# Preparing the Strassen-style blocks of Wo in small pieces inside the loop and reading them back from DRAM

## What was changed

Wo now comes in four chunks of the columns of its quarters' rows as they lie in DRAM, 512 wide. During the seven loop steps from the second on, four pieces (128x512) are prepared in each step: GpSimd makes the difference if the block has one, ScalarE the high part, VectorE the low part, and both are stored to a DRAM tensor `wo_dram`, 28 pieces in all. Three of the 14 finished tiles (1 MB each) are loaded to the staging area while the loop goes on, the other eleven at its end, each as soon as the weights that lie there are dead. The homes of the blocks change accordingly, the loads of y and x for the first two pairs move, and the shared tile `s24` becomes two tiles, `s2` and `s4`, so that the four sums of a pair no longer wait for one another's reader. The first-pair products wait for `wo_loaded` in place of `wo_split`. Not shown below: in the stretch behind the last step, all `turned`, `wo_high` and `wo_low` calls are taken out, and a few `gather`, `left_low` and `correction` calls change places.

```diff
         xt_rows = xt[:].rearrange("p b k n -> p b (k n)")
-        HALF = KD // 2
-        piece_at = place["stage"]
-        raw = [stage[:, n].rearrange("p k n -> p (k n)") for n in range(NS)]
-        raw.append(over("raw_last", [P, HALF * BANK], place["wkv_hi"])[:])
+        BLOCK = HALF * BANK * 4
         home = {
-            Y11_W11: (place["wkd_hi"], place["wkd_lo"]),
-            S1_T1: (place["w_hi0"], place["w_hi0"] + 8192),
-            S2_T2: (place["w_lo0"], place["w_lo0"] + 8192),
-            S4_W22: (place["w_hi1"], place["w_hi1"] + 8192),
-            S3_T3: (place["w_lo1"], place["w_lo1"] + 8192),
-            Y12_W21: (piece_at + 8192, piece_at + 2 * 8192),
-            Y22_T4: (piece_at, place["wkv_hi"]),
+            Y11_W11: (place["stage"], place["stage"] + BLOCK),
+            S1_T1: (place["stage"] + 2 * BLOCK, place["wkd_hi"]),
+            S2_T2: (place["wkd_lo"], place["wkv_hi"]),
+            S4_W22: (place["w_hi0"], place["w_hi0"] + BLOCK),
+            S3_T3: (place["w_lo0"], place["w_lo0"] + BLOCK),
+            Y12_W21: (place["w_hi1"], place["w_hi1"] + BLOCK),
+            Y22_T4: (place["w_lo1"], place["w_lo1"] + BLOCK),
         }
         wo_hi = [over(f"wo_hi{n}", [P, HALF, BANK], home[n][0], F32R) for n in range(PRODUCTS)]
         wo_lo = [over(f"wo_lo{n}", [P, HALF, BANK], home[n][1], F32R) for n in range(PRODUCTS)]
 
-        y_in = [over("y_in0", [P, 2, 2, BANK], place["xt"]), over("y_in1", [P, 2, 2, BANK], place["xin"])]
-        x_res = [over("x_res0", [P, 2, 2, BANK], place["rot"]), over("x_res1", [P, 2, 2, BANK], place["probs"])]
+        wo_raw = [over(f"wo_raw{r}", [P, 4, BANK], place["stage"] + r * BLOCK) for r in range(2)]
+        wo_cut_hi = [over(f"wo_cut_hi{r}", [P, BANK], place["stage"] + 2 * BLOCK + 2 * r * BANK * 4, F32R)
+                     for r in range(2)]
+        wo_cut_lo = [over(f"wo_cut_lo{r}", [P, BANK], place["stage"] + 2 * BLOCK + (2 * r + 1) * BANK * 4, F32R)
+                     for r in range(2)]
+
+        y_in = [over("y_in0", [P, 2, 2, BANK], place["xt"]), over("y_in1", [P, 2, 2, BANK], place["rot"])]
+        x_res = [over("x_res0", [P, 2, 2, BANK], place["xin"]), over("x_res1", [P, 2, 2, BANK], place["probs"])]
         s3 = over("s3", [P, BANK], place["ckv"])
-        s24 = over("s24", [P, BANK], place["ckvt_lo"])
+        s2 = over("s2", [P, BANK], place["ckvt_lo"])
+        s4 = over("s4", [P, BANK], place["modul"])
...
+        CHORE_STEPS = [Seq(0, 1)] + [Seq(half, par) for half in range(1, 4) for par in range(2)]
...
+        CUTS = (Y11_W11, S4_W22, Y12_W21, S1_T1, S3_T3, S2_T2, Y22_T4)
+        W11, W12, W21, W22 = range(4)
+        CUT_OF = {Y11_W11: W11, S4_W22: W22, Y12_W21: W21, S1_T1: W11, S3_T3: W12, S2_T2: W22, Y22_T4: W21}
+        N_CUTS = HALF * PRODUCTS
+        PER_STEP = 4
+        CHORES = N_CUTS // PER_STEP
+
+        def cut(u):
+
+            chunk, k = divmod(u, PRODUCTS)
+            return chunk, k, CUTS[k]
+
+        def cut_source(u):
+            chunk, _, n = cut(u)
+            return wo_raw[chunk % 2][:, CUT_OF[n], :]
...
-            def step(s):
+            def load_raw(chunk):
+
+                if chunk < 2:
+                    sp.wait_ge(w_split, N_EARLY)
+                else:
+                    sp.wait_ge(wo_split, PRODUCTS * (chunk - 1))
+                for q in range(4):
+                    sp.dma_start(wo_raw[chunk % 2][:, q, :],
+                                 wo_t[q, :, chunk * BANK:(chunk + 1) * BANK]).then_inc(raw_loaded[chunk % 2], 16)
+
+            def store_cut(u):
+                if u < N_CUTS:
+                    chunk, k, n = cut(u)
+                    sp.wait_ge(wo_split, u + 1)
+                    for part, src in ((0, wo_cut_hi), (1, wo_cut_lo)):
+                        sp.dma_start(wo_dram[n, part, :, chunk * BANK:(chunk + 1) * BANK], src[u % 2][:].bitcast(F32)
+                                     ).then_inc(wo_stored[u % 2], 16)
+                    if k == PRODUCTS - 1 and chunk + 2 < HALF:
+                        load_raw(chunk + 2)
+
+            def step(s, chore=CHORES):
                 far = s.next().next()
+                store_cut(chore * PER_STEP)
                 load_x(far.next())
+                store_cut(chore * PER_STEP + 1)
                 store_stat(far)
                 load_stat(far)
+                store_cut(chore * PER_STEP + 2)
                 load_xt(far)
                 store_y(s.prev().prev())
+                store_cut(chore * PER_STEP + 3)
...
+            def load_block(n, part):
+                dst = (wo_hi, wo_lo)[part][n]
+                sp.dma_start(dst[:].rearrange("p k n -> p (k n)").bitcast(F32), wo_dram[n, part]).then_inc(wo_loaded[n], 16)
...
+            load_raw(0)
+            load_raw(1)
+            for chore, s in enumerate(CHORE_STEPS):
+                step(s, chore)
+            for r in range(2):
+                sp.wait_ge(wo_stored[r], 16 * N_CUTS)
+            load_block(Y11_W11, 0)
+            load_block(Y11_W11, 1)
+            load_block(S1_T1, 0)
+            with sp.Fori(4, B // 2 - 2) as half:
                 for par in range(2):
                     step(Seq(half, par))
...
+            def load_y_early(p):
+                for q in range(2):
+                    sp.wait_ge(y_stored[q], 16 * (p + 1))
+                sp.dma_start(y_in[p][:].rearrange("p a c n -> p a (c n)"),
+                             y_dram[2 * p * P:2 * (p + 1) * P, :].rearrange("(a p) n -> p a n", a=2)
+                             ).then_inc(y_loaded[p], 16)
+
+            first, second = Pair(0, 0), Pair(0, 1)
             sp.wait_ge(h_ready, 2 * B)
-            load_first = [Pair(0, 0), Pair(0, 1)]
-            sp.dma_start(y_in[0][:].rearrange("p a c n -> p a (c n)"),
-                         y_dram[0:2 * P, :].rearrange("(a p) n -> p a n", a=2)).then_inc(y_loaded[0], 16)
+            load_y_early(0)
             sp.wait_ge(bn_done, 2 * B)
             sp.wait_ge(h_split, 2 * B)
-            sp.dma_start(y_in[1][:].rearrange("p a c n -> p a (c n)"),
-                         y_dram[2 * P:4 * P, :].rearrange("(a p) n -> p a n", a=2)).then_inc(y_loaded[1], 16)
+            load_residual(first)
+            sp.wait_ge(ckv_done, B)
+            load_block(S1_T1, 1)
+            load_block(S2_T2, 0)
             store_y(LAST.prev().prev())
             sp.wait_ge(kv_done, B)
-            sp.dma_start(raw[3], wo_t[2]).then_inc(raw_loaded[3], 16)
-            sp.wait_ge(wo_split, 2)
-            sp.wait_ge(t_ready, 2)
-            sp.dma_start(raw[1], wo_t[1]).then_inc(raw_loaded[4], 16)
+            load_block(S2_T2, 1)
+            sp.wait_ge(q_done, QC * (B - 1) + 1)
+            for n in (S4_W22, S3_T3):
+                for part in range(2):
+                    load_block(n, part)
+            sp.wait_ge(q_done, QC * B)
+            load_block(Y12_W21, 0)
             sp.wait_ge(qt_done, QC * B)
-            load_residual(load_first[0])
+            load_y_early(1)
+            load_block(Y12_W21, 1)
             store_y(LAST.prev())
+            for part in range(2):
+                load_block(Y22_T4, part)
             sp.wait_ge(pt_done, HK * B)
-            load_residual(load_first[1])
+            load_residual(second)
             store_y(LAST)
...
+            def prepare_cut(u):
+
+                if u >= N_CUTS:
+                    return
+                chunk, k, n = cut(u)
+                q = wo_raw[chunk % 2]
+                w11, w12, w21, w22 = (q[:, i, :] for i in range(4))
+                sources = {S1_T1: (w12, w11), S3_T3: (w22, w12), S2_T2: (w22, w11), Y22_T4: (w21, w22)}
+                if n in sources:
+                    if n == S1_T1:
+                        pool.wait_ge(raw_loaded[chunk % 2], 64 * (chunk // 2 + 1))
+
+                    pool.wait_ge(wo_split, chunk * PRODUCTS + 3)
+                    wait(pool, t_ready, chunk * 4 + k - 3)
+                    pool.tensor_tensor(q[:, CUT_OF[n], :], *sources[n], ALU.subtract).then_inc(t_ready, 1)
+
+            def step(s, chore=CHORES):
                 ahead, a = s.next(), s.prev()
+                prepare_cut(chore * PER_STEP)
                 normalize_probs(a.prev(), 3)
                 centre(ahead)
                 scale(ahead)
+                prepare_cut(chore * PER_STEP + 1)
                 normalize_probs(a, 0)
                 normalize_probs(a, 1)
                 pick(ahead.next())
+                prepare_cut(chore * PER_STEP + 2)
                 normalize_probs(a, 2)
                 h_low(ahead, 0)
                 h_low(ahead, 1)
+                prepare_cut(chore * PER_STEP + 3)
...
-            def turned(dst, a, b):
-                pool.tensor_tensor(dst, a, b, ALU.subtract).then_inc(t_ready, 1)
...
-
-            @of_existing
-            def middle_sum(p):
-                y = y_in[p.par]
                 pool.wait_ge(s_ready, p.after(4, 2))
-
```

(156 more changed lines are left out.)

4 lines of the change are left out of this document (removed).

## The program it belongs to

```python
def layer(x, t_emb, W_ada, b_ada, Wq, Wkd, Wku, Wvu, Wo):      # x: (32, 128, 1024), 16 heads of 64, 4 kv heads
    proj = t_emb @ W_ada.T + b_ada
    scale, shift = (proj[:, :C], proj[:, C:])
    h = (x - mu) * jax.lax.rsqrt(var + LN_EPS)
    h = h * (1.0 + scale[:, None, :]) + shift[:, None, :]
    q = (h @ Wq.T).reshape(B, T, N_HEADS, HEAD_DIM).transpose(0, 2, 1, 3)
    c_kv = h @ Wkd.T
    k = (c_kv @ Wku.T)...;  v = (c_kv @ Wvu.T)...              # rope on q and k, kv heads repeated
    attn = jax.nn.softmax(q @ k.T / 8, axis=-1)                # T = 128: the mask leaves all keys visible
    y = attn @ v
    out = y.transpose(0, 2, 1, 3).reshape(B, T, C) @ Wo.T
    return x + out
```

## The kernel as it stood

| | us |
|---|---|
| median of 3 runs | 1179.69 (1179.36 to 1182.33) |
| the profiled execution | 1177.53 |
| its span in the profile | 1175.6 |
| TensorE busy | 1094.8 (93%) |
| VectorE busy | 784.2 (67%) |
| ScalarE busy | 684.8 (58%) |
| GpSimd busy | 492.3 (42%) |

### One profiled run, no edit

The page is one execution under the profiler, slowest core; times in us unless marked ns, Lnnn a source line. Parts: engine busy times, 40 slices in busy tenths (PEclk is TensorE's granted clock), DMA queues, the critical chain, the costliest instruction groups (busy, mean ns, idle before and its releaser), DMA issues.

```text
span 1175.6 us, 19346 instructions
## 1 busy us (share of the span) xinstructions
PE 1094.8 (93%) x5968; PEld 923.3 (79%) x5968; DVE 784.2 (67%) x1479; ACT 684.8 (58%) x2117; POOL 492.3 (42%) x366
## 2 busy tenths in 40 slices
PE   4779999999999999999999999996468999999998
PEld 2568888888888888888888888884346888888887
DVE  1468777877777777777777777788435555555554
ACT  1368788878886887788778877876222222222221
POOL 0345454545454545454555455555403232323230
PEclk9989999999999999999999999998788999999999
DMA  8934422232223221332232232132016444444431
GB/s 281 262 106 148 99 60 76 58 98 66 68 58 98 76 58 59 98 76 58 61 95 76 58 64 92 41 132 83 18 36 233 151 171 161 161 161 164 173 145 71
DMA packets 50734, 124.95 MB, mean 106 GB/s; under 512 B 8720, under 2 KB 25232, under 8 KB 49936
## 3 DMA queue, kind: packets, MB, share of 16 engines
q1 hardware_dynamic: 49984, 124.44, 34.2%
q10 hardware_dynamic: 720, 0.14, 0.1%
HBM read 90.97 MB, written 33.59 MB: 106 GB/s over the span
## 4 chain that ended last, share of the span: by engine, by line
PE 73%; ACT 10%; DVE 7%; DMA 5%; issue 4%; SPq 0%; POOL 0%; ACTq 0%; DVEq 0%
PE bank L908 27%; PE bank L738 21%; PE bank L698 7%; PE bank L711 7%; ACT probs L1051 4%; PE bank L692 2%; PE bank L690 2%; PE bank L691 2%; ACT h L998 2%; ACT y_corr L973 2%; PE bank L794 2%; PE bank L795 2%; DMA stat_dram<-mv 1%; DVE wo_lo L1218 1%; DVE yt L1356 1%
## 5 line engine op out<-in xcount | busy, mean ns | idle before, releaser
L578 POOL TENSOR_TENSOR probs<-probs,rsum 128x512 f32<-128x512 f32 x128 | 135.5, 1059 | 189.5 <-DVE rsum L1346 189.5
L908 PE MATMUL bank<-wo_hi,h_hi 128*128 128x512 f32 x448 | 181.2, 405 | 35.9 <-issue 14.7
L738 PE MATMUL bank<-w_hi,h_hi 128*128 128x512 f32 x496 | 200.3, 404 | 0.0
L738 PE MATMUL bank<-w_hi,h_lo 128*128 128x512 f32 x496 | 195.5, 394 | 0.0
L738 PE MATMUL bank<-w_lo,h_hi 128*128 128x512 f32 x496 | 194.5, 392 | 0.0
L1051 ACT ACTIVATE probs<-bank,negmax 128x128 f32<-128x128 f32 x512 | 180.5, 372 | 15.2 <-DVE negmax L1340 12.8
L908 PE MATMUL bank<-wo_hi,h_lo 128*128 128x512 f32 x448 | 178.4, 398 | 0.0
L908 PE MATMUL bank<-wo_lo,h_hi 128*128 128x512 f32 x448 | 177.3, 396 | 0.0
L1435 DVE TENSOR_TENSOR x_res<-bank,x_res 128x512 f32<-128x512 f32 x128 | 87.0, 690 | 132.1 <-PE bank L908 129.6
L568 POOL TENSOR_TENSOR xt<-xt,stat 128x1024 f32<-128x1024 f32 x32 | 77.9, 2433 | 149.2 <-DMA xt<-x_t 109.6
L1340 DVE TENSOR_REDUCE negmax<-bank 128x4 f32<-128x512 f32 x128 | 88.2, 689 | 71.7 <-PE bank L692 71.7
(11 more groups left out here) (110 smaller groups left out, 2515.4 us busy)
## 6 DMA issues: line engine op xcount, KB each, us to landing
xin<-x_in SPq DMA_DIRECT2D x32, 512.0 KB, 3.3
xt<-x_t SPq DMA_DIRECT2D x32, 512.0 KB, 6.1
y_dram<-yt SPq DMA_DIRECT2D x32, 512.0 KB, 6.6
y_in<-y_dram SPq DMA_DIRECT2D x16, 1024.0 KB, 4.8
x_res<-x_in SPq DMA_DIRECT2D x16, 1024.0 KB, 4.8
out<-x_res SPq DMA_DIRECT2D x32, 512.0 KB, 2.6
stat<-stat_dram SPq DMA_DIRECT2D x32, 128.0 KB, 5.3
stage<-wo_t SPq DMA_DIRECT2D x4, 1024.0 KB, 10.2
```

Of the source, the lines that this page charges most:

```text
L578: pool.tensor_tensor(probs[:, u], probs[:, u], rsum[:, u, :].unsqueeze(2).to_broadcast([P, G, P]), ALU.mult).then_inc(p_ready, 1)
L738: last = pe.matmul(ps_q[c][:], a[:, s.par, k, :], w[c][:, k, :], start=(k == 0 and n == 0), stop=(k == KD - 1 and n == 2))
L908: last = pe.matmul(acc[:], a[:, k, :], w[:, k, :], start=(not adds and k == 0 and m == 0), stop=(k == HALF - 1 and m == 2), skip_group_che ...
```

## On the chip

New time over old: 1.0157, so slower.

The changed kernel takes 1199.80 us (median; 1199.34 to 1200.48), the kernel before, run beside it, 1181.01 us (1179.36 to 1183.96): ratio 1.0157, 95% interval 1.0133 to 1.0181. It is slower by 1.6%. The profiled execution took 1199.34 us, its span is 1197.5 us (before: 1177.53 and 1175.6).

The account below looks back on a forecast made before the run. It took both loops as bound by TensorE and the stretch between them by a GpSimd-led preparation chain. 1179.7 - 25 (idle time) - 7 (clock) + 3 (loop) = 1151 us, range 1139 to 1168.

Parts of the forecast that it names:

- idle time: Between the loops, TensorE waits on a preparation chain; taking it off removes about 25 of 35.9 us idle.
- slow clock: Between the loops, where a matmul took 482 ns: fewer pauses keep the clock up, giving back about 7 us more.
- the blocks read back: Behind the last step, eleven 1 MB tiles take 33 us at 353 GB/s; products need them over 45 us, transfers nearly keep up.
- most hides: In seven loop steps, pieces cost ScalarE 2.4, VectorE 2.7 us a step against 4.7 and 5.8 idle; 3 us lost altogether.
- the loop's price: In the seven steps with pieces, 3 us lost in all through delayed exponents and transposes.
- The way to the other side: Loads at half rate add 33 us at the end, pieces lengthen seven steps by 19 us: 1200 us; slower given 0.04.

## Looking back

### Why the prediction was wrong

I forecast 1151 us: idle time and slow clock in the transition less by 25 and 7 us, the loop longer by 3 us, nothing from the blocks read back. The kernel took 1199.8 us against 1181.0 before.

**The main cause.** The pieces of Wo lengthened the seven loop steps that hold them from 162.7 to 207.2 us, by 44.5 us. With no pieces made and everything else kept (the blocks read from a filler), those steps took 164.6 us and the kernel 1155.4 us, 2.2% faster than before.

**The step that failed: "most hides".** I charged the four pieces of a step against the idle time of ScalarE and VectorE in it (4.7 and 5.8 us), said that most of them hides, and put down 3 us for all seven steps; they cost 44.5 us. Idle time of an engine is not room in the chain that runs through it. The step's work goes GpSimd, ScalarE, VectorE, TensorE and round again, each engine takes its instructions in order, and the idle time stands where an engine waits for the one before it. A piece in front of the work of that chain delays it by the piece and by the wait for the engine that prepares it. In one such step ScalarE waited 1.87 us for the difference and cut it, modulated the next sequence after it, and TensorE then stood still for 3.61 us before the transposes. Moving only the third piece of each step to the step's end, with the same work in the same steps, brought the seven steps from 207.2 to 194.0 us (the step behind them took 2.2 us of that back) and the kernel from 1199.8 to 1189.4 us. Steps whose third piece, the one ahead of that modulation, needed a difference took 30.6 to 31.6 us, the others 26.6 to 28.3 us; of two steps with two differences each, the one with a difference in the third place took 30.6 us and the other 26.6 us.

**What the 44.5 us consist of.** 30.2 us are idle time of TensorE (1.9 to 32.0 us), 14.3 us are the same matmuls taking longer, about 10 of them by a lower clock (granted 0.94 for 1.00; 20.8 us busy at half the clock), which I had left out of the loop's price altogether. By cause: with GpSimd's 16 differences left out the steps fell to 191.7 us, so the differences cost 15.5 us in the one execution traced. Of the other 29 us, 27.1 went when no piece was made at all. They come with cutting 28 pieces on ScalarE and VectorE, four to a step, and with the loads: in the first step ScalarE stood 8.4 us before a raw chunk not yet landed, which costs that step about 5 us (an estimate from the kernel with two pieces in a step, where a first step with such a wait took 29.2 us and later ones with the same pieces 23.9 to 24.7). How the rest divides was not measured. With two pieces in a step over 14 steps the loop still lost 36.4 us: steps with a difference in the second place took 25.1 to 27.5 us, where a step of the kernel before takes 23.3.

**Rivals that fell.** The 56 stores of finished pieces are not it: without them the DMA rate in the seven steps fell from 145 to 78 GB/s and the steps from 207.2 to 206.2 us. ScalarE's wait for a difference is not all of it: with the four differences of a chunk made in a row that wait fell from 13.8 to 3.4 us and the steps only to 205.2 us, since GpSimd's own next work then stood behind four of them.

**The transition: the idle time was right, the clock was not.** From the first Wo product to the last wait before the second loop I expected 25 us less idle time of TensorE, and it was 21 (43.5 to 22.4 us). I expected 7 us from a clock that would stay up, and got nothing: TensorE was busy 45.0 us before and 47.0 us after, at granted clocks of 0.81 and 0.80. Which part of the change won the 21 us (the preparation gone from this stretch, the earlier loads of y and x, the shared tile made two) was not measured apart. The waits that remain, for low parts of y (12.1 and 5.5 us) and for an addition into x (3.5 us), are spread through the whole stretch. The Trainium skill says in "TensorE: Matmul & The Clock Gate", Part 1, that "the default state is throttled, and activity releases the throttle"; the trace agrees in part. TensorE was busy without a break from 856.1 to 865.1 us, and its granted clock was 0.50 (1.2 GHz) in the first 3 us and 1.00 (2.4 GHz) in the last 3; but it was 1.00 from 907.1 to 910.1 us too, where TensorE did nothing. Four of the kernels tried passed the transition at 0.91 and in 63 us in place of 69, in the one compared with waits of the same length. What sets that was not found, and it is not all gain: their second loops began at half the clock and took 289.5 us or more, where the changed kernel's took 287.0.

**The blocks read back: right.** I expected that eleven transfers of 1 MB nearly keep up. The rate reached 428 GB/s, and no product waited for a block.

**The way to the other side** that I named gave 1200 us, the time that came out, but not by its road: it had the loads 33 us late and the steps 2.7 us longer each. That the sum fits is luck. The loads were never late, and the steps were 6.4 us longer each, more than twice all that VectorE needs for four pieces.

### What to carry to other kernels

Work moved into a loop that one engine fills to 99% is not free because the other engines have idle time. It costs least where it stands behind everything the loop's chain needs, on each of its engines: here one piece in four moved there gave back 11 of 44.5 us, though even then the steps were not as short as without pieces. Don't compare the work with an engine's idle time; follow the chain of one step, ask what each in-order queue does next for the bottleneck engine, and try the new work at the end of the step first. Price separately any part that ties two engines together, such as a difference by one that another waits for, and the clock that TensorE loses once it begins to wait.

### What the runs showed of the hardware

VectorE's addition of two SBUF operands took more than three times as long when it began just behind a GpSimd instruction that was still running. `k_rope` (min/median/max ns), before and then after:

```profile
L1320 DVE TENSOR_TENSOR k_rope<-k_rope,rot x9: 414/417/417, 89.7 to 277.7; 128x256 f32<-128x256 f32 x9
```

```profile
L1352 DVE TENSOR_TENSOR rot<-bank,sink x8: 414/415/415, 93.5 to 297.4; 128x256 f32<-128x256 f32 x8
L1365 DVE TENSOR_TENSOR k_rope<-k_rope,rot x8: 414/1374/1377, 95.6 to 299.1; 128x256 f32<-128x256 f32 x8
```

The product `rot<-bank,sink`, of the same size but with one operand in PSUM, stayed at 415 ns. The addition had not been changed: a piece ahead of it moved it in time onto GpSimd's `h_lo` (272.98 to 274.25 us beside 273.16 to 274.53 us in one step), and with the third piece at the end of the step it took 416 ns again. That is about 0.8 us a step, just ahead of TensorE's transposes. It was 1372 ns too where GpSimd made no differences at all, so it is the meeting that counts and not the new work on GpSimd. The order counts as well: in the kernel before, the 128x512 addition `q_rope` took 682 ns alone, 691 ns where GpSimd's `h_lo` began 0.38 us behind it, and 1636 ns where it began 0.20 us behind an `h_lo`. The Trainium skill, "GPSIMD Engine Reference", section 1, Specifications, says that GpSimd shares its SBUF interfaces with VectorE, with "contention with DVE instructions in a 2-port perf mode or with two SBUF inputs"; these rows agree in both halves, the addition with two SBUF inputs slowed and the product with a PSUM input not.
